# A decoder layer on one core: the calls of four engines put in another order, and PSUM banks assigned anew

## What was changed

No call is added or removed. The lists of GpSimd, ScalarE, VectorE and TensorE get another order, the table of PSUM banks is another, and the products of the feed-forward (`gate`, `lin`), which had banks 0 to 2 by turns with banks 6 and 7 for the accumulators (`acc`), are now placed by the table in all eight banks, as are the accumulators. The order of the loads on SyncE stays.

The diff, without the rest of ScalarE's list and parts of the lists for the second half of the kernel:

```diff
@@ -104,7 +104,6 @@
 
 
         bank = [ctx.enter_context(nc.psum_tensor(f"bank{i}", [P, 512], f32)) for i in range(8)]
-        ACC = (6, 7)
         LAST = 2
         where = {}
         before = {}
@@ -182,28 +181,26 @@
 
 
         BANKS = (
-            (("xqk", 0), ("energy", 2), ("lnT0", 3), ("attn", 1), ("o", 0), ("xm", 1), ("w2h", 0),),
-            (("xqk", 1), ("energy", 3), ("q", 1), ("attn", 2), ("o", 1), ("kvm", 3), ("attT", 2),),
-            (("xqk", 2), ("kv", 0), ("attT", 0), ("attn", 3), ("lnT1", 0), ("attn", 4), ("attT", 3),),
-            (("xqk", 3), ("q", 0), ("kvm", 0), ("kv", 6), ("lnT1", 1), ("attn", 5), ("lnT2", 0), ("o", 3), ("xm", 2),
-             ("lnT2", 2),),
-            (("energy", 0), ("kv", 1), ("kv", 4), ("aT", 0), ("q", 2), ("attn", 6), ("lnT2", 1), ("lnT1", 2),
-             ("xm", 3), ("lnT2", 3),),
-            (("energy", 1), ("kv", 2), ("kv", 5), ("aT", 1), ("q", 3), ("attn", 7), ("w2h", 1), ("lnT1", 3),
-             ("w2h", 3),),
-            (("lnT0", 0), ("kv", 3), ("kvm", 1), ("attT", 1), ("kvm", 2), ("aT", 2), ("w2h", 2),),
-            (("lnT0", 1), ("lnT0", 2), ("attn", 0), ("kv", 7), ("xm", 0), ("aT", 3), ("o", 2),),
+            (("clock", 7), ("energy", 1), ("lnT0", 3), ("kv", 5), ("kv", 6), ("attT", 0), ("kvm", 3), ("aT", 3),
+             ("o", 3), ("lnT1", 3), ("gate", 4), ("acc", 0), ("gate", 14),),
+            (("xqk", 0), ("q", 0), ("kvm", 0), ("attn", 3), ("o", 1), ("xm", 1), ("aT", 2), ("o", 2), ("lnT1", 2),
+             ("lin", 1), ("xm", 2), ("lin", 5), ("gate", 8), ("lin", 10), ("lin", 13),),
+            (("xqk", 1), ("q", 1), ("attn", 0), ("aT", 1), ("lnT1", 0), ("attn", 5), ("attT", 3), ("gate", 6),
+             ("lin", 7), ("gate", 11), ("gate", 15),),
+            (("xqk", 2), ("kv", 2), ("q", 2), ("kvm", 2), ("w2h", 0), ("lin", 3), ("lin", 6), ("gate", 10),
+             ("lin", 12), ("lin", 14),),
+            (("xqk", 3), ("lnT0", 2), ("kv", 4), ("attn", 2), ("o", 0), ("q", 3), ("attn", 7), ("lnT2", 1),
+             ("lin", 0), ("gate", 2), ("lin", 2), ("gate", 5), ("lnT2", 2), ("lin", 8), ("lin", 11), ("acc", 3),),
+            (("lnT0", 0), ("kv", 0), ("energy", 3), ("xm", 0), ("w2h", 1), ("w2h", 3), ("gate", 7), ("gate", 9),
+             ("gate", 12), ("acc", 2),),
+            (("lnT0", 1), ("kv", 1), ("kv", 3), ("kvm", 1), ("aT", 0), ("attT", 1), ("attn", 4), ("attT", 2),
+             ("w2h", 2), ("lin", 4), ("lnT2", 3), ("lin", 9), ("gate", 13), ("lin", 15),),
+            (("energy", 0), ("energy", 2), ("attn", 1), ("kv", 7), ("lnT1", 1), ("attn", 6), ("lnT2", 0),
+             ("gate", 0), ("gate", 1), ("gate", 3), ("xm", 3), ("acc", 1),),
         )
-        place(("clock", 7), 7)
         for b, units in enumerate(BANKS):
             for unit in units:
                 place(unit, b)
-
-        for i in range(G * J):
-            place(("gate", i), (2 * i) % 3)
-            place(("lin", i), (2 * i + 1) % 3)
-        for n in range(2 * G):
-            place(("acc", n), ACC[n % 2])
 
         block = ctx.enter_context(nc.Block())
 
@@ -303,19 +300,18 @@
             split_qkv(0)
             split_qkv(1)
             residual_bias(0)
+            split_w13(0)
             butterfly(0)
-            butterfly(1)
-            split_w13(0)
             split_w13(1)
-            butterfly(2)
+            for i in range(1, 6):
+                butterfly(i)
+            split_w2(0)
+            split_w13(2)
+            split_w2(1)
+            split_w13(3)
             residual_bias(1)
-            butterfly(3)
-            split_w13(2)
-            butterfly(4)
-            butterfly(5)
-            split_w13(3)
-            for i in range(0, 4):
-                split_w2(i)
+            split_w2(2)
+            split_w2(3)
             for i in range(0, 14):
                 hidden_lo(i)
 
@@ -441,96 +437,106 @@
 
 
             load_exp_table()
+            cross_projection(0)
+            cross_projection(1)
             split_qkv(0)
-            for i in range(0, 3):
-                cross_projection(i)
             split_qkv(1)
-            cross_projection(3)
             turn_hi(0, 0)
             turn_hi(0, 1)
-            for i in range(0, 3):
-                softmax_exp(i)
             q_clamp(0)
-            softmax_exp(3)
+            cross_projection(2)
+            softmax_exp(0)
+            cross_projection(3)
+            q_clamp(1)
+            softmax_exp(1)
+            split_w13(0)
+            k_exponential(0)
             q_exponential(0)
-            k_exponential(0)
-            softmax_norm(0)
             k_exponential(1)
-            split_w13(0)
-            k_exponential(2)
-            q_clamp(1)
             turn_hi(0, 2)
             turn_hi(0, 3)
+            softmax_norm(0)
             q_exponential(1)
+            k_exponential(2)
+            split_w13(1)
             k_exponential(3)
-            split_w13(1)
-            turn_att(0)
+            softmax_exp(2)
+            softmax_norm(1)
+            softmax_norm(2)
+            q_clamp(2)
             k_exponential(4)
-            split_w13(2)
-            softmax_norm(1)
-            k_exponential(5)
             turn_attn(0)
             turn_attn(1)
-            split_w13(3)
             split_wo()
+            q_exponential(2)
+            split_w13(2)
+            k_exponential(5)
+            softmax_exp(3)
+            turn_att(0)
             k_exponential(6)
-            softmax_norm(2)
-            k_exponential(7)
-            softmax_norm(3)
             turn_att(1)
             turn_2(0)
-            q_clamp(2)
             turn_2(1)
-            q_exponential(2)
+            k_exponential(7)
             q_clamp(3)
+            split_w2(0)
             q_exponential(3)
             shift_row(0)
             shift_row(1)
-            split_w2(0)
+            softmax_norm(3)
             shift_row(2)
             shift_row(3)
             split_w2(1)
-            turned_w2(0)
             split_w2(2)
+            split_w13(3)
             turn_attn(2)
             turn_attn(3)
-            turn_att(2)
             turn_hi(2, 0)
             turn_hi(2, 1)
...
@@ -779,95 +785,87 @@
             consts(3)
             for i in range(0, 4):
                 row_stats(0, i)
-            for i in range(0, 8):
+            for i in range(0, 11):
                 row_scale(0, 0, i)
+            for i in range(0, 4):
+                normalize(0, i)
             consts(0)
-            for i in range(8, 11):
-                row_scale(0, 0, i)
-            for i in range(0, 3):
-                normalize(0, i)
-            row_max(0)
-            normalize(0, 3)
-            row_stats(0, 4)
-            row_max(1)
-            for i in range(5, 8):
-                row_stats(0, i)
             turn_lo(0, 0)
             turn_lo(0, 1)
+            row_max(0)
+            row_max(1)
+            for i in range(4, 8):
+                row_stats(0, i)
             row_scale(0, 1, 0)
-            row_max(2)
             row_scale(0, 1, 1)
-            row_max(3)
-            softmax_recip(0)
-            for i in range(2, 5):
+            consts(1)
+            for i in range(2, 9):
                 row_scale(0, 1, i)
-            consts(1)
-            row_scale(0, 1, 5)
-            consts(2)
-            softmax_recip(1)
-            row_scale(0, 1, 6)
-            row_scale(0, 1, 7)
-            softmax_recip(2)
-            row_scale(0, 1, 8)
+            kv_bias(0)
             row_scale(0, 1, 9)
-            kv_bias(0)
-            kv_bias(1)
             row_scale(0, 1, 10)
             normalize(0, 4)
-            normalize(0, 5)
+            softmax_recip(0)
+            consts(2)
+            for i in range(5, 8):
+                normalize(0, i)
+            kv_bias(1)
+            row_max(2)
+            kv_bias(2)
+            turn_lo(0, 2)
             k_elu(0)
-            kv_bias(2)
-            normalize(0, 6)
-            normalize(0, 7)
+            turn_lo(0, 3)
             q_elu(0)
+            kv_bias(3)
+            q_elu(1)
             k_elu(1)
+            kv_bias(4)
+            softmax_recip(1)
             k_elu(2)
-            kv_bias(3)
-            turn_lo(0, 2)
-            turn_lo(0, 3)
+            k_elu(3)
             kv_blocks(0)
-            q_elu(1)
-            k_elu(3)
-            kv_bias(4)
             kv_bias(5)
             kv_blocks(1)
             attn_denominator(0)
+            attn_denominator(1)
             attn_recip(0)
-            attn_denominator(1)
+            softmax_recip(2)
+            attn_denominator(2)
             attn_rows(0)
-            attn_denominator(2)
-            softmax_recip(3)
+            attn_denominator(3)
             attn_recip(1)
             attn_recip(2)
             attn_rows(1)
-            attn_denominator(3)
             attn_recip(3)
             attn_rows(2)
             attn_rows(3)
+            k_elu(4)
             kv_bias(6)
+            row_max(3)
```

(273 more changed lines are left out.)

## The computation

```python
def layer(x, ctx):
    # 1: linear attention, 16 heads of 16
    h = layernorm(x)
    q, k, v = h @ q_w.T + q_b, h @ k_w.T + k_b, h @ v_w.T + v_b      # split in heads
    qp, kp = elu(q) + 1, elu(k) + 1
    kv = einsum('bhsd,bhse->bhde', kp, v)
    z = einsum('bhsd,bhd->bhs', qp, kp.sum(axis=2))[..., None]
    x = x + (einsum('bhsd,bhde->bhse', qp, kv) / (z + 1e-6)) @ o_w.T + o_b
    # 2: cross attention
    query, key = ctx @ Wq.T + bq, ctx @ Wk.T + bk
    attention = softmax(query @ key.T)
    x = x + einsum('bln,bmn->blm', layernorm(x), attention)
    # 3: feed-forward
    h = layernorm(x)
    hidden = fwht(silu(h @ W1.T) * (h @ W3.T))                      # over 1024, scaled by 1/32
    return x + hidden @ W2.T
```

## Where the time went without the edit

| | before |
|---|---|
| time, median of 3 runs | 149.19 us (148.93 to 149.26) |
| span of the profiled execution | 147.3 us |
| TensorE matmul busy | 130.7 us, 89% |
| VectorE busy | 93.7 us, 64% |
| ScalarE busy | 62.8 us, 43% |
| GpSimd busy | 56.1 us, 38% |
| mean granted TensorE clock | 0.988 of full speed |

### One profiled run, no edit

How to read it: one execution, slowest core, us unless ns; L and a number is a source line. 1 busy time by engine, 2 the same in 40 slices (tenths; PEclk the granted TensorE clock), 3 DMA queues, 4 the chain that set the end, 5 groups by cost and what they waited for, 6 DMA issues and landing times.

```text
span 147.3 us, 2115 instructions
## 1 busy us (share of the span) xinstructions
PE 130.7 (89%) x726; PEld 109.9 (75%) x726; DVE 93.7 (64%) x250; ACT 62.8 (43%) x122; POOL 56.1 (38%) x36
## 2 busy tenths in 40 slices
PE   7875994995999569679998999999999999999990
PEld 7334883784987369568987888999898888889990
DVE  0599999999949999999699599113304211120331
ACT  4063783592595537089170650335230533313300
POOL 0036890619999913330060330243330640333000
PEclk9999999599999999999999999999999999999999
DMA  4999500041400000000000000000001100000004
GB/s 132 312 369 370 225 0 2 0 147 41 172 2 0 0 0 0 4 0 0 7 0 0 0 0 0 4 0 0 0 0 57 61 29 0 0 0 0 4 0 142
DMA packets 5338, 7.67 MB, mean 52 GB/s; under 512 B 337, under 2 KB 4177, under 8 KB 5329
## 3 DMA queue, kind: packets, MB, share of 16 engines
q1 hardware_dynamic: 5328, 7.54, 15.2%
HBM read 6.49 MB, written 1.05 MB: 51 GB/s over the span
## 4 chain that ended last, share of the span: by engine, by line
PE 64%; DVE 25%; ACT 3%; DMA 3%; issue 2%; SPq 1%; DVEq 0%
PE bank L1132 30%; PE bank L1154 15%; DVE kvs L664 5%; PE bank L1053 5%; PE bank L1087 4%; DVE ln L605 4%; PE bank L1011 3%; DMA res<-x 3%; PE bank L1041 3%; DVE stats L560 2%; DVE qp L649 1%; PE bank L1075 1%; DVE res L621 1%; PE bank L992 1%; DVE nt L587 1%
## 5 line engine op out<-in xcount | busy, mean ns | idle before, releaser
L299 POOL TENSOR_TENSOR hid_lo<-eq,hid_hi 128x512 fp32r<-128x512 f32 x14 | 18.1, 1294 | 41.5 <-ACT hid_hi L329 40.0
L734 DVE TENSOR_TENSOR eq<-bank,qp 128x512 f32<-128x512 f32 x16 | 11.0, 688 | 32.3 <-PE bank L1132 25.1
L1132 PE MATMUL bank<-lnT_hi,w_lo 128*128 128x512 f32 x64 | 20.3, 397 | 0.0
L1132 PE MATMUL bank<-lnT_hi,w_hi 128*128 128x512 f32 x64 | 20.2, 397 | 0.0
L1132 PE MATMUL bank<-lnT_lo,w_hi 128*128 128x512 f32 x64 | 20.1, 394 | 0.0
L329 ACT ACTIVATE hid_hi<-eq 128x512 fp32r<-128x512 f32 x16 | 10.1, 630 | 22.6 <-PE bank L1154 18.6
L1154 PE MATMUL bank<-w_lo,hid_hi 128*128 128x256 f32 x64 | 18.1, 283 | 0.0
L1154 PE MATMUL bank<-w_hi,hid_lo 128*128 128x256 f32 x64 | 18.1, 283 | 0.0
L1154 PE MATMUL bank<-w_hi,hid_hi 128*128 128x256 f32 x64 | 18.1, 282 | 0.0
L434 ACT ACTIVATE qp<-bank 128x512 f32<-128x512 f32 x16 | 9.5, 592 | 15.4 <-PE bank L1132 15.4
L1132 PEld LDWEIGHTS bank<-lnT_lo,w_hi 128*128 128x128 f32 x64 | 12.1, 189 | 2.9
(11 more groups left out here) (112 smaller groups left out, 264.9 us busy)
## 6 DMA issues: line engine op xcount, KB each, us to landing
w_raw<-w1T SPq DMA_DIRECT2D x2, 512.0 KB, 10.1
w2a<-w2T SPq DMA_DIRECT2D x1, 1024.0 KB, 10.8
w_raw<-w3T SPq DMA_DIRECT2D x2, 512.0 KB, 3.3
out<-res SPq DMA_DIRECT2D x3, 256.0 KB, 2.1
ctx_sb<-ctxT SPq DMA_DIRECT2D x2, 256.0 KB, 3.9
res<-x SPq DMA_DIRECT2D x2, 256.0 KB, 3.6
kvs<-kv_wT SPq DMA_DIRECT2D x1, 512.0 KB, 6.2
res<-x SPq DMA_DIRECT2D x1, 512.0 KB, 7.0
```

The costliest lines, as they stand in the source:

```text
L299: nc.gpsimd.tensor_tensor(hs[1][:, i % 3, :], hid[:, i % 2, :], hs[0][:, i % 3, :], ALU.subtract).then_inc(hid_lo, 1)
L734: nc.vector.tensor_tensor(hid[:, i % 2, :], bank[where["lin", i]][:, :], gated[:, i % 2, :], ALU.mult).then_inc(hid_done, 1)
L1132: last = nc.tensor.matmul(ps[:, :], w13[wp][:, which, k, j * P:(j + 1) * P], lnT[xp][:, g, k, :], start=(n == 0 and k == 0), stop=(n == 2 ...
```

## Expected

VectorE was taken to bound the first half, TensorE the second. Terms 1.5 + 1.0 + 0.2 + 0.5 = 3.2 us, discounted a third for new waits, gave 149.2 - 2.2 = 147.0 us; range 144.2 to 149.8.

## On the chip

New time over old: 1.042, so slower.

The new kernel is slower: the ratio to the kernel before is 1.042, with a 95% interval of 1.039 to 1.046. The times after were 155.26, 156.01, 159.78 and 161.69 us (median 157.89), those before 148.38 to 149.26 us.

The account below looks back on a forecast made before the run.

Parts of the forecast that it names:

- What bounds the kernel: VectorE bounds before the third layer norm of the first token group; TensorE runs without a wait from 65.3 to 142.9 us.
- The eight banks for the feed-forward: Second half, gate and lin: eight PSUM banks instead of three have no wait to remove.
- One stall avoided, 1.5 us.: First half, VectorE: two GpSimd operations of about 2.4 us leave it or move to its end, saving about 1.5 us.
- the low part of the output weights wo: Split of wo no longer stalls about 1 us behind GpSimd before the first output add; 0.2 us counted.
- The wait of 2.02 us before the seventh kv_bias: VectorE's wait of 2.02 us there gets k_elu(4) and more to fill it; 1.0 us counted.
- The sum: 1.5 + 1.0 + 0.2 + 0.5 = 3.2 us at best, a third discounted for new waits: 149.2 - 2.2 = 147.0 us.
- One more Hadamard product ahead of the second half: One more product, 0.47 us of 0.94, moves from the second half into TensorE's earlier idle time; 0.5 us counted.
- The way to the other side: GpSimd operations at 60 to 68 us stall third norm and normalize; two stalls beyond savings give about 151 us; slower 0.21.

## Review

### Why the prediction was wrong

I forecast 147.0 us, 2.2 us less than before; the kernel took 155.6 us, a ratio of 1.042.

**The main cause.** Some of VectorE's instructions that read only SBUF (the elu on the keys, `k_elu`; the normalize of a layer norm; small constants; the steps of the reciprocal root, of which one took 2.27 us instead of 0.16) stand still while a GpSimd operation that reads SBUF runs. The new order makes this cost more in the first half, where VectorE sets the time. That half ends with the normalizes of the first group's third layer norm, which start the feed-forward. With the same instructions VectorE was busy 59.9 us instead of 55.9 up to there, and idle 2.0 us more; the point came 6.0 us later (71.3 against 65.3 us), and the rest of the kernel took nearly the same time (82.4 and 82.0 us). With twelve of GpSimd's operations of about 2.4 us made short in both kernels, and every list left in its order, the same point came at 56.7 us in the new kernel and at 56.0 us in the old one: 5.3 of the 6.0 us were gone. In time the two were then 2.1 us apart, where they had been 6.5; about a third is left, part of it behind GpSimd's operations that stayed whole (a constant took 2.38 us instead of 0.22), the rest open. With only five butterfly steps, the last weight split and the second bias add made short, the new kernel took 148.0 to 151.2 us in four executions, instead of 155.3 to 161.7; the kernel before, with nothing made short, took 149.0.

The Trainium skill, page "SBUF — State Buffer", section "Who interferes with whom", states that a VectorE instruction with two SBUF inputs, or one in a two-port mode, and a GpSimd instruction that reads SBUF exclude each other for the whole instruction, and that a VectorE instruction with at most one SBUF input outside those modes is spared. The traces agree on the two inputs: k_elu (two SBUF inputs) took 0.42 us alone and up to 2.47 us beside GpSimd, while kv_bias, the sum that brings keys and values from PSUM (one input in PSUM), stayed at 0.68 us on average in both kernels, and three statistics with one SBUF input took 1.06 us together, as usual, during a bias add of GpSimd. Instructions with one SBUF tensor as input stood still too: a multiply over 128x2 elements took 2.35 instead of 0.16 us, and four normalizes 3.43 instead of 1.38. Whether these ran in a two-port mode no trace shows.

**What bounds the kernel.** Right: VectorE up to the third norm, TensorE after it. The eight banks for the feed-forward had no wait to remove: TensorE waited for no bank before and for none after.

**"One stall avoided, 1.5 us."** This is the step that failed. I expected VectorE to stand still 1.5 us less in the first half, because two of GpSimd's operations leave it or move to its end. GpSimd's work there did fall, from 36.5 to 32.8 us busy, but I had counted its operations and not which VectorE instructions stand beside them. The stalls that I looked at did shrink: k_elu from 10.4 to 9.1 us, and the low part of the output weights wo, counted 0.2 us, from 1.8 to 0.7. But the four first normalizes were drawn ahead of two small constants, which now fell on GpSimd's splits of the query, key and value weights and cost 3.6 us instead of 0.4; and the twelve normalizes went from 7.2 to 10.4 us, because those of the second group fell on a weight split and a butterfly (21.5 to 26.2 us) and those of the third norm on the last weight split. In sum VectorE, with the same instructions, was busy 3.95 us more, and not 1.5 us less.

**The wait of 2.02 us before the seventh kv_bias, counted 1.0 us.** It went away, as forecast. But new waits of 4.0 us came in, 2.2 us of them for the attention products and 1.1 us for the first output projection, so that VectorE was idle 2.0 us more. TensorE had stood idle for 3.31 us behind two stalled k_elus, and then the granted clock averaged 0.59 in 40 to 44 us, so that 16 attention products took 3.49 us instead of 2.02. I had not counted that a stall on VectorE can be paid a second time through TensorE's clock. The chain is read from the trace; when 22 filler products kept the clock full there, the 16 products took 2.02 us again, but the filler ran 2.3 us too long, and the share of the clock alone stays open.

**The sum.** I took a third off 3.2 us for new waits, which makes 2.1 us and not the 2.2 us that I used; it does not matter beside the miss.

**One more Hadamard product ahead of the second half, counted 0.5 us.** TensorE's busy time after the third norm did fall, from 77.9 to 77.0 us, but two new waits of 0.9 and 0.7 us ate it: 82.4 us against 82.0.

**The way to the other side.** I had named it: GpSimd's last weight split and bias add falling on the third norm and its normalize, two such stalls, 151 us. The mechanism was right; the place held only a part. In the profiled execution the four normalizes lost 2.0 us there (3.43 us instead of 1.4), and they had lost 1.0 us there before (2.41 us). The range up to 149.8 us gave this case and its like too little room: I had seen the mechanism, 7 us of stall in one group of eight instructions, and still gave the reordering a small spread.

### What to carry to other kernels

A reorder of VectorE's or GpSimd's list must be costed by pairs: for each long GpSimd operation, which VectorE instruction with inputs only in SBUF is due while it runs. Put there the VectorE work that reads PSUM or that the trace shows unharmed (here the layer-norm statistics), and see that no gapless block of GpSimd operations meets a run of SBUF-only instructions on the path; each instruction of the run can lose the rest of one operation. Removing one stall may only hand it to the next such instruction, so follow the freed time to the end of the stage before counting it, with TensorE's clock after the wait included.

### What the runs showed of the hardware that was not expected

The stall can change its victim and keep its size. In the new kernel the four first normalizes began at 9.44 us, 1.06 us ahead of GpSimd's weight splits, and took 1.38 us; the constants behind them then took 3.6 us, and the whole block was done at 14.4 us, after 4.9 us. With the butterflies, the last weight split and the second bias add made short, the same normalizes began at 10.25 us, only 0.65 us ahead of the same splits, and took 4.43 us, with the constants cheap again (0.22 and 0.16 us); the block took 4.7 us. Putting the constants ahead of the normalizes did the same: 4.44 us for the normalizes, and the block was done at 14.3 us.

A gain of 6.1 us in VectorE's stage, from five shortened butterfly steps, shrank to 1.7 us in the span (153.7 to 152.0): 2.0 us went to a longer stall of the same four normalizes (5.46 instead of 3.43 us), and most of the rest to TensorE's half clock (0.50 in 68 to 72 us) after it had stood idle for them for 1.91 us: the 24 products of the output projection behind it took 5.2 us instead of 3.1.
